# Opening of an eight-core attention and feed-forward kernel: x requested ahead of the weights, first Q and K a tile behind the transposes, V nine tiles behind, ones and squares early

## The chip, the cores and the metric

The kernel runs on the 8 cores of one Trainium2 chip. Each core computes one of the 8 elements of the batch (2048 x 1024), with all weights, and no core talks to another. A core has TensorE (PE), VectorE (DVE), ScalarE (ACT), GpSimd (POOL) and SyncE (SP), which only issues transfers; 16 DMA engines serve its queues. The metric is the device time of the slowest core in microseconds (us).

## The reference

Transformer layer, per batch element, with S = 2048, D = 1024, 16 heads of 64 and 3072 hidden units:

```python
x = x + layernorm(attn(layernorm(x), Wq, bq, Wk, bk, Wv, bv, Wo, bo))
x = x + layernorm(ffn(layernorm(x), w_gate, w_up, w_down))
# attn: q, k, v = x @ W + b, split into 16 heads; causal softmax(q k^T / 8) v; @ Wo + bo
# ffn: wg, wu, wd = int weights / 127; (silu(x wg^T) * (x wu^T)) wd^T
```

## The kernel before

Each engine has a program of its own (`pe_prog`, `act_prog`, `dve_prog`, `pool_prog`, `sp_prog`), and they meet at semaphores only; each executes in the order in which its program is written. x is cut into 16 row tiles of 128 (NJ); four tiles make a block of 512 columns of the transposed x. The kernel has an opening, an attention part over 8 pairs of heads, the output projection and the feed-forward. Everything behind the opening is ordered by `full_walk`, a generator that all engines read; the change does not touch it.

The opening, which ends with the first score matmul (L575):

- SP requests the x tiles (L1109) into ten buffers: tiles 0 to 2, then the bias of V (L1111), then it waits for `m_wv`, the landing of V's first weights (L1106), and requests tiles 3 to 9; tile j from 10 on waits until ScalarE has normalized tile j - 10 (L1108). All are 512 KB.
- POOL requests V's weights (L1008, `wv`, 128 x 4096, read as f32 and written as bf16) and the weights of Q and K for pair 0 (`wqk_load(0)`, L996, 128 x 2048). This goes through another queue (q0, software) than SP's (q1, hardware).
- DVE takes the statistics of a tile (L800 twice, L803), and from tile 3 on evicts V of the tile three behind (`v_out`, L814 and L815).
- POOL makes mean and 1/sigma of the tile (L1015, L972, L973, L974), then sets the ones columns of V's tile j (L1017), which the attention uses for the row sums. After all 16 tiles it squares Q and K of pair 0 (`square`, L990), four blocks each; before, at tile 12, it requests the weights of pair 1.
- ACT normalizes the tile to bf16 (L702), copies the transposes of the tile before out of PSUM (L707) and, at odd tiles from 5, adds the bias to the finished Q or K block (`qk0_out`, L694).
- PE transposes tile j (`head_t`, L516, 8 matmuls), computes V's first half for tile j - 1 (`head_v`, L464, 8 matmuls of 512 columns) and at odd j from 5 on a Q or K block of pair 0 (`head_qk`, L476, 8 matmuls of 512 columns). A block si needs tiles 4 si to 4 si + 3. V's second half belongs to the attention part.
- Behind the loop: the norms of Q and K (L489), V of the last tiles, and a bound for the exponent (L500, L509), on which the first exponential waits.

V of tile j goes to PSUM bank j % 4, the transposes to banks 4 and 5, Q and K to banks 6 and 7. `claim(b)` makes PE wait until the bank's last content is evicted.

Of the kernel before, what the change touches and what calls it, by code (L numbers as in the profile page):

```python
# [17 lines left out]
NB = S // 512  # L18
# [124 lines left out]
def post_walk():  # L143

    n = 0

    def wo(j):
        for h in range(2):
            for i in range(4):
                yield ("wo", j, h, i)  # L150
        yield ("lnz", j)
        yield ("lnx", j - 1)
        yield ("sq", j - 1)

    yield ("sq", 2)
    yield ("yn", 0)
    yield ("yn", 1)
    yield from wo(4)
    yield ("recip", 31)
    yield ("t2", 0)  # L160
    yield ("t2", 1)
    yield ("yn", 2)
    yield ("yn", 3)
    yield from wo(5)
    yield ("t2", 2)
    yield ("t2", 3)
    yield ("yn", 4)
    yield from wo(6)
    yield ("scale", 31)
    for j in range(7, NJ):  # L170
        yield ("t2", j - 3)
        yield ("yn", j - 2)
        yield from wo(j)
        yield ("gu", n)
        n += 1
    yield ("t2", NJ - 3)
    yield ("yn", NJ - 2)
    yield ("lnx", NJ - 1)
    yield ("sq", NJ - 1)
    yield ("gu", n)  # L180
    yield ("t2", NJ - 2)
    yield ("yn", NJ - 1)
    yield ("gu", n + 1)
    yield ("t2", NJ - 1)
    n += 2
    while n < len(GU_ORDER):
        yield ("gu", n)
        n += 1


def full_walk():

    for ev in attention_walk():
        if ev not in (("recip", 31), ("scale", 31)):
            yield ev
    yield from post_walk()


def build_program():
# [34 lines left out]
    s_v = sbuf("s_v", 24576, BF16, "v")  # L234
# [68 lines left out]
    m_vo = sem("v_ones")  # L303
# [143 lines left out]
    def pe_prog(pe):  # L447
# [79 lines left out]
        def head_v(j):  # L527
            pe.wait_ge(m_xc, j + 1)
            for i in range(4):
                v_piece(0, j, i, j % 4)  # L530
# [7 lines left out]
        pe.wait_ge(m_cst, 16)  # L538
        for j in range(NJ):
            head_t(j)  # L540
            if 1 <= j <= 13:
                head_v(j - 1)
            if j >= 5 and j % 2 == 1:
                head_qk("qk"[j // 2 % 2], j // 4 - 1)
        head_qk("q", 3)
        head_qk("k", 3)
        head_v(13)
        norms("q", 0, fbank())
        n["f"] += 1
        head_v(14)  # L550
        norms("k", 0, fbank())
        n["f"] += 1
        head_v(15)
        bound_row(0, fbank())
        n["f"] += 1
# [128 lines left out]
    def act_prog(act):  # L684
# [12 lines left out]
        for t in range(NJ + 1):  # L697
            if t < NJ:
                act.wait_ge(m_rs, t + 1)
                if t >= 2:  # L700
                    act.wait_ge(m_xt, t - 1)
                act.activation(xn_at(t), x0_at(t), AF.Identity, bias=lncell(t, 2),  # L702
                               scale=lncell(t, 1)).then_inc(m_xn, 1)
            if t >= 1:
                j = t - 1
                act.wait_ge(m_xt, j + 1)
                act.copy(xt_tile(j), bank(4 + j % 2).bitcast(BF16)[:, 0:1024].rearrange(  # L707
                    "p (c n) -> p c n", c=ND)).then_inc(m_xc, 1)
                if j >= 5 and j % 2 == 1:
                    qk0_out("qk"[j // 2 % 2], j // 4 - 1, (j - 5) // 2)  # L710
        qk0_out("q", 3, 6)
        qk0_out("k", 3, 7)

# [78 lines left out]
    def dve_prog(v):  # L792
# [47 lines left out]
        for t in range(NJ):  # L840
            v.wait_ge(m_xp[t % 10], 16 * (t // 10 + 1))
            if t >= 4:
                v.wait_ge(m_rs, t - 3)
            stats(x0_at(t), t)
            if t >= 3:
                if t == 3:
                    v.wait_ge(m_bv, 16)
                v_out(0, t - 3, (t - 3) % 4)
        v_out(0, 13, 1)
        norm_max("q", 0)  # L850
        fills[0] += 1
        v_out(0, 14, 2)
        norm_max("k", 0)
        fills[0] += 1
        v_out(0, 15, 3)
        bound_max(0)
        fills[0] += 1
# [104 lines left out]
    def pool_prog(g):  # L962
# [42 lines left out]
            g.dma_start(s_wdt[n["wd"]][:], dWd[n["wd"]]).then_inc(m_wd, 16)  # L1005
            n["wd"] += 1

        g.dma_start(s_wv[:], dWv[0]).then_inc(m_wv, 16)  # L1008
        wqk_load(0)
        g.wait_ge(m_ones, 1)  # L1010
        for j in range(NJ):
            g.wait_ge(m_var, j + 1)
            if j >= 4:
                g.wait_ge(m_xn, j - 3)
            step(g.tensor_copy(mx1[:, j:j + 1], mean_at(j)))  # L1015
            rsigma(j, lncell(j, 1), var_at(j), mean_at(j), EPS, lncell(j, 2), m_rs)
            g.memset(s_v[:, 1536 * j:1536 * (j + 1)].rearrange("p (a n) -> p a n", n=192)[:, :, 64:128],  # L1017
                     1.0).then_inc(m_vo, 1)
            if j == 12:
                wqk_load(1)  # L1020
        for si in range(NB):
            square("q", 0, si, si == 0)
            square("k", 0, si, False)
        wqk_load(2)
        g.wait_ge(m_vp, NJ)
# [76 lines left out]

    def sp_prog(sp):
        for j in range(NJ):
            if j == 3:
                sp.wait_ge(m_wv, 16)  # L1106
            if j >= 10:
                sp.wait_ge(m_xn, j - 9)  # L1108
            sp.dma_start(x0_at(j), dX[128 * j:128 * (j + 1), :]).then_inc(m_xp[j % 10], 16)  # L1109
            if j == 2:  # L1110
                sp.dma_start(s_bv[:], dBv).then_inc(m_bv, 16)  # L1111
        sp.dma_start(s_bo[:], dBo).then_inc(m_bo, 16)

# [104 lines left out]
```

## Time and profile before

| | |
|---|---|
| time, median of 2 runs | 1058.21 us (1057.96 to 1058.45) |
| the profiled execution's own time | 1059.57 us |
| its span on the slowest core (core 5) | 1058.0 us |
| spans of the 8 cores | 1051.6 to 1058.0 us |
| PE busy | 978.1 us (92% of the span) |
| ACT, DVE, POOL busy | 485.0, 379.6, 205.3 us |
| first score matmul of core 5 | 83.78 us |
| mean granted TensorE clock of core 5 | 0.990 |

The profile is of one execution, on its slowest core; the times of its rows are counted from the start of the span. PE is busy nearly throughout; the exception is the first 31 us of the opening.

### The profile page before, as it was taken

To read this page: it belongs to the slowest core of one execution; us is meant where nothing else is said; L and a number is where in the kernel's file an instruction comes from. 1 tells how busy PE (TensorE), PEld (TensorE's weight loads), DVE (VectorE), ACT (ScalarE), POOL (GpSimd) and SP (SyncE) were. 2 spreads that over 40 slices of the span, in tenths; PEclk is the share of its full clock that TensorE was granted. 3 is DMA by queue.
4 is the path that set the end of the run, shared out by engine and by line. 5 is a ranking of instruction groups with operands and counts; after the bars stand their busy time and mean duration, and the time that the engine had idled before them with its cause. 6 is when DMAs were issued, how large, how long until landed. Compare 5 with 4: busy or idle time off the path is not lost.

```text
span 1058.0 us, 16241 instructions; the slowest of 8 cores (1051.6 to 1058.0 us)
## 1 busy us (share of the span) xinstructions
PE 978.1 (92%) x4952; PEld 419.2 (40%) x4952; DVE 379.6 (36%) x713; ACT 485.0 (46%) x586; POOL 205.3 (19%) x401
## 2 busy tenths in 40 slices
PE   2899999999988989788899999999999999999996
PEld 1443333333333333233444444444444444444442
DVE  2634444444443444356566121221221222222222
ACT  2656777777788888976555311111111111010111
POOL 2562111111111111205544100000000000111110
PEclk9999999999999999999899999999999999999999
DMA  8614212020232111511932453333332220223321
GB/s 205 219 23 89 41 22 42 22 42 22 41 62 42 32 32 33 170 32 36 238 126 81 78 93 60 60 60 60 60 60 50 41 40 1 100 89 110 105 95 60
DMA packets 35057, 76.06 MB, mean 72 GB/s; under 512 B 12768, under 2 KB 12896, under 8 KB 34720
## 3 DMA queue, kind: packets, MB, share of 16 engines
q0 software_dynamic: 11728, 35.66, 18.4%
q1 hardware_dynamic: 22816, 39.20, 11.6%
q8 instruction: 45, 0.74, 0.3%
q14 instruction: 36, 0.29, 0.1%
q10 hardware_dynamic: 432, 0.17, 0.1%
HBM read 87.33 MB, written 14.94 MB: 97 GB/s over the span
## 4 chain that ended last, share of the span: by engine, by line
PE 80%; issue 6%; ACT 5%; DMA 4%; DVE 3%; POOL 2%; SPq 0%; ACTq 0%; POOLq 0%; DVEq 0%
PE ps L678 16%; PE ps L654 15%; PE ps L661 15%; PE ps L595 10%; PE ps L476 8%; PE ps L575 5%; PE ps L632 5%; PE ps L464 4%; ACT s_p L738 4%; DMA s_wv<-wv 2%; DVE s_small L800 1%; DMA den<-s_oab 1%; PE ps L516 1%; DMA s_x<-x 1%; DVE s_v L815 0%
## 5 line engine op out<-in xcount | busy, mean ns | idle before, releaser
L738 ACT ACTIVATE s_p<-ps,s_small 128x1024 bf16<-128x1024 f32 (+1 forms) x320 | 296.0, 985 | 82.0 <-PE ps L575 79.8
L654 PE MATMUL ps<-s_xt,s_gu 128*128 128x512 bf16 x768 | 181.4, 379 | 2.7 <-ACT s_stg L780 2.7
L661 PE MATMUL ps<-s_xt,s_gu 128*128 128x512 bf16 x768 | 181.4, 379 | 0.0
L780 ACT ACTIVATE s_stg<-ps 128x512 bf16<-128x512 f32 x96 | 57.2, 596 | 240.6 <-PE ps L654 240.6
L678 PE MATMUL ps<-s_wd,s_h 128*128 128x512 bf16 x768 | 165.9, 379 | 0.0
L950 DVE TENSOR_TENSOR s_h<-s_stg,ps 128x512 bf16<-128x512 bf16 x96 | 66.0, 687 | 262.1 <-PE ps L661 238.6
L595 PE MATMUL ps<-s_p,s_v 128*128 128x512 bf16 (+3 forms) x640 | 145.2, 349 | 4.4 <-DVE s_oab L900 2.2
L476 PE MATMUL ps<-s_xt,s_wqk 128*128 128x512 bf16 x512 | 129.7, 382 | 0.0
L575 PE MATMUL ps<-s_q,s_k 64*128 64x512 bf16 (+3 forms) x640 | 96.0, 350 | 22.9 <-ACT s_p L738 22.1
L654 PEld LDWEIGHTS ps<-s_xt,s_gu 128*128 128x128 bf16 x768 | 75.0, 98 | 92.9 <-issue 3.2
L661 PEld LDWEIGHTS ps<-s_xt,s_gu 128*128 128x128 bf16 x768 | 75.2, 98 | 90.6
L678 PEld LDWEIGHTS ps<-s_wd,s_h 128*128 128x128 bf16 x768 | 75.1, 98 | 90.6
L788 ACT ACTIVATE s_xs<-s_xs,s_small 128x1024 f32<-128x1024 f32 x16 | 18.4, 1148 | 152.7 <-POOL s_small L977 152.7
L595 PEld LDWEIGHTS ps<-s_p,s_v 128*128 128x128 bf16 x640 | 50.8, 97 | 82.0 <-issue 50.9
L464 PE MATMUL ps<-s_wv,s_xt 128*128 128x512 bf16 x256 | 65.7, 391 | 9.0 <-DVE s_v L815 4.7
L972 POOL TENSOR_SCALAR s_small<-s_small 128x1 f32<-128x1 f32 x48 | 22.9, 478 | 245.9 <-DVE s_small L803 243.2
L476 PEld LDWEIGHTS ps<-s_xt,s_wqk 128*128 128x128 bf16 x512 | 48.9, 98 | 52.4 <-issue 2.2
L990 POOL TENSOR_TENSOR s_q<-s_q 128x512 bf16<-128x512 bf16 x32 | 33.2, 1037 | 177.3 <-DVE s_q L877 176.6
L575 PEld LDWEIGHTS ps<-s_q,s_k 64*128 64x128 bf16 x640 | 25.9, 93 | 98.1 <-issue 96.7
L1002 POOL DMA_DIRECT2D s_gu<-wgu x24 | 13.0, 543 | 223.1 <-PE ps L661 222.5
L867 DVE TENSOR_TENSOR s_p<-s_p,s_cst 128x256 bf16<-128x256 bf16 x128 | 36.5, 301 | 51.2 <-ACT s_p L738 51.0
L990 POOL TENSOR_TENSOR s_q<-s_k 128x512 bf16<-128x512 bf16 x32 | 33.2, 1038 | 94.3 <-DVE s_k L877 93.4
(77 smaller groups left out, 696.1 us busy)
## 6 DMA issues: line engine op xcount, KB each, us to landing
s_gu<-wgu POOLq DMA_DIRECT2D x24, 512.0 KB, 5.4
s_xs<-x SPq DMA_DIRECT2D x16, 512.0 KB, 4.1
s_r<-inv SPq DMA_DIRECT2D x64, 128.0 KB, 3.4
y<-s_xs SPq DMA_DIRECT2D x16, 512.0 KB, 2.9
s_x<-x SPq DMA_DIRECT2D x12, 512.0 KB, 10.3
s_wd<-wd POOLq DMA_DIRECT2D x24, 256.0 KB, 6.0
s_wqk<-wqk POOLq DMA_DIRECT2D x8, 512.0 KB, 5.9
s_xb<-x POOLq DMA_DIRECT2D x8, 512.0 KB, 8.4
```

Source lines behind the costliest of these rows:

```text
L464: m = pe.matmul(bank(b), xt(j // 4, kc, 128 * (j % 4), 128), s_wv[:, 512 * kc:512 * (kc + 1)], start=(kc == 0), stop=(kc == ND - 1))
L476: m = pe.matmul(bank(b), wqk_at(c, w)[:, 128 * kc:128 * (kc + 1)], xt(si, kc, 0, 512), start=(kc == 0), stop=(kc == ND - 1))
L575: m = pe.matmul(bank(2 * (u % 2) + i)[:, 0:w], k_at(c)[64 * i:64 * i + 64, 128 * kt:128 * (kt + 1)], q_at(c)[64 * i:64 * i + 64, 512 * b + ...
L595: m = pe.matmul(bank(4 + i)[:, off:512], v_at(kt, c)[:, 64 * i:64 * i + 128], p_at(u)[:, 512 * i:512 * i + w], start=(u in GROUP_BEGIN), s ...
L632: m = pe.matmul(bank(b), q_at(c)[:, 128 * j:128 * (j + 1)], wo_at(c)[:, 512 * h:512 * (h + 1)], start=(c == 0), stop=(c == ND - 1))
L654: m = pe.matmul(bank(bg), s_gu[:, 2048 * (hc % 4) + 128 * kc: 2048 * (hc % 4) + 128 * (kc + 1)], xt(si, kc, 0, 512), start=(kc == 0), stop ...
L661: m = pe.matmul(bank(bg + 1), s_gu[:, 2048 * (hc % 4) + 1024 + 128 * kc: 2048 * (hc % 4) + 1024 + 128 * (kc + 1)], xt(si, kc, 0, 512), sta ...
L678: m = pe.matmul(bank(b), h_at(hc, 128 * j, 128), s_wdt[hc][:, 512 * h:512 * (h + 1)], start=(hc == 0), stop=(hc == NHC - 1))
L738: act.activation(dst, src, AF.Exp, bias=nB[:, c:c + 1], scale=QSCALE).then_inc(m_ex, 1)
L780: act.activation(s_stg[:, 512 * (k % 2):512 * (k % 2 + 1)], bank(bg), AF.Silu, bias=0.0, scale=1.0 / 127.0).then_inc(m_si, 1)
L950: v.tensor_tensor(h_at(hc, 512 * si, 512), s_stg[:, 512 * (k % 2):512 * (k % 2 + 1)], bank(bg + 1), ALU.mult).then_inc(m_h, 1)
L990: g.tensor_mul(s_q2[:, 2048 * (i % 2) + 512 * si:2048 * (i % 2) + 512 * (si + 1)], src, src).then_inc(m_sq, 1)
```

## The change

Six edits, all of the opening:

- SP requests all x tiles without the wait for V's weights, and the bias of V behind tile 8 instead of tile 2.
- POOL first sets the ones of tiles 0 to 7, requests the weights of Q and K behind tile 0's statistics and those of V behind tile 3's. The ones of tiles 8 to 15 stay in the loop. The squares of the first two blocks of Q and K go into the loop, at tiles 8, 9, 12 and 13; the weights of pair 1 are requested behind the loop.
- PE computes Q and K of block si at tiles 4 si + 4 and 4 si + 5 (`HEAD_QK`), before the V of the same tile; V stands nine tiles behind the transposes.
- ACT evicts those blocks at the same tiles.
- DVE evicts V eleven tiles behind the statistics; the rest follow behind the loop.
- At the end V of tile 13 and 14 stand one place later relative to the norms.

```diff
--- before.py
+++ after.py
@@ -196,6 +196,9 @@
     yield from post_walk()
 
 
+HEAD_QK = {4: ("q", 0), 5: ("k", 0), 8: ("q", 1), 9: ("k", 1), 12: ("q", 2), 13: ("k", 2)}
+
+
 def build_program():
     nc = bass.Bass("TRN2", target_bir_lowering=False)
 
@@ -538,18 +541,21 @@
         pe.wait_ge(m_cst, 16)
         for j in range(NJ):
             head_t(j)
-            if 1 <= j <= 13:
-                head_v(j - 1)
-            if j >= 5 and j % 2 == 1:
-                head_qk("qk"[j // 2 % 2], j // 4 - 1)
+            if j in HEAD_QK:
+                head_qk(*HEAD_QK[j])
+            if j >= 9:
+                head_v(j - 9)
         head_qk("q", 3)
+        head_v(7)
         head_qk("k", 3)
-        head_v(13)
+        for j in range(8, 13):
+            head_v(j)
         norms("q", 0, fbank())
         n["f"] += 1
-        head_v(14)
+        head_v(13)
         norms("k", 0, fbank())
         n["f"] += 1
+        head_v(14)
         head_v(15)
         bound_row(0, fbank())
         n["f"] += 1
@@ -706,8 +712,9 @@
                 act.wait_ge(m_xt, j + 1)
                 act.copy(xt_tile(j), bank(4 + j % 2).bitcast(BF16)[:, 0:1024].rearrange(
                     "p (c n) -> p c n", c=ND)).then_inc(m_xc, 1)
-                if j >= 5 and j % 2 == 1:
-                    qk0_out("qk"[j // 2 % 2], j // 4 - 1, (j - 5) // 2)
+                if j in HEAD_QK:
+                    w, si = HEAD_QK[j]
+                    qk0_out(w, si, 2 * si + (w == "k"))
         qk0_out("q", 3, 6)
         qk0_out("k", 3, 7)
 
@@ -842,16 +849,18 @@
             if t >= 4:
                 v.wait_ge(m_rs, t - 3)
             stats(x0_at(t), t)
-            if t >= 3:
-                if t == 3:
+            if t >= 11:
+                if t == 11:
                     v.wait_ge(m_bv, 16)
-                v_out(0, t - 3, (t - 3) % 4)
-        v_out(0, 13, 1)
+                v_out(0, t - 11, (t - 11) % 4)
+        for j in range(5, 13):
+            v_out(0, j, j % 4)
         norm_max("q", 0)
         fills[0] += 1
-        v_out(0, 14, 2)
+        v_out(0, 13, 1)
         norm_max("k", 0)
         fills[0] += 1
+        v_out(0, 14, 2)
         v_out(0, 15, 3)
         bound_max(0)
         fills[0] += 1
@@ -1005,8 +1014,12 @@
             g.dma_start(s_wdt[n["wd"]][:], dWd[n["wd"]]).then_inc(m_wd, 16)
             n["wd"] += 1
 
-        g.dma_start(s_wv[:], dWv[0]).then_inc(m_wv, 16)
-        wqk_load(0)
+        def v_ones(j):
+            g.memset(s_v[:, 1536 * j:1536 * (j + 1)].rearrange("p (a n) -> p a n", n=192)[:, :, 64:128],
+                     1.0).then_inc(m_vo, 1)
+
+        for j in range(8):
+            v_ones(j)
         g.wait_ge(m_ones, 1)
         for j in range(NJ):
             g.wait_ge(m_var, j + 1)
@@ -1014,12 +1027,19 @@
                 g.wait_ge(m_xn, j - 3)
             step(g.tensor_copy(mx1[:, j:j + 1], mean_at(j)))
             rsigma(j, lncell(j, 1), var_at(j), mean_at(j), EPS, lncell(j, 2), m_rs)
-            g.memset(s_v[:, 1536 * j:1536 * (j + 1)].rearrange("p (a n) -> p a n", n=192)[:, :, 64:128],
-                     1.0).then_inc(m_vo, 1)
-            if j == 12:
-                wqk_load(1)
-        for si in range(NB):
-            square("q", 0, si, si == 0)
+            if j == 0:
+                wqk_load(0)
+            if j == 3:
+                g.dma_start(s_wv[:], dWv[0]).then_inc(m_wv, 16)
+            if j >= 8:
+                v_ones(j)
+            if j in (8, 9):
+                square("qk"[j - 8], 0, 0, j == 8)
+            if j in (12, 13):
+                square("qk"[j - 12], 0, 1, False)
+        wqk_load(1)
+        for si in (2, 3):
+            square("q", 0, si, False)
             square("k", 0, si, False)
         wqk_load(2)
         g.wait_ge(m_vp, NJ)
@@ -1102,12 +1122,10 @@
 
     def sp_prog(sp):
         for j in range(NJ):
-            if j == 3:
-                sp.wait_ge(m_wv, 16)
             if j >= 10:
                 sp.wait_ge(m_xn, j - 9)
             sp.dma_start(x0_at(j), dX[128 * j:128 * (j + 1), :]).then_inc(m_xp[j % 10], 16)
-            if j == 2:
+            if j == 8:
                 sp.dma_start(s_bv[:], dBv).then_inc(m_bv, 16)
         sp.dma_start(s_bo[:], dBo).then_inc(m_bo, 16)
```

PE's list of instructions, the opening loop before the change, tiles 0 to 6 (L516 transposes, L464 V, L476 Q or K):

```order
L516 MATMUL ps<-s_cst_57,s_xn_54 128x128 x16
L464 MATMUL ps<-s_wv_48,s_xt_47 128x512 x8
L516 MATMUL ps<-s_cst_57,s_xn_54 128x128 x8
L464 MATMUL ps<-s_wv_48,s_xt_47 128x512 x8
L516 MATMUL ps<-s_cst_57,s_xn_54 128x128 x8
L464 MATMUL ps<-s_wv_48,s_xt_47 128x512 x8
```

And PE's list of the changed kernel from its start to tile 12 (L519 transposes, L467 V, L479 Q or K):

```order
L519 MATMUL ps<-s_cst_57,s_xn_54 128x128 x40
L479 MATMUL ps<-s_xt_47,s_wqk_46 128x512 x8
L519 MATMUL ps<-s_cst_57,s_xn_54 128x128 x8
L479 MATMUL ps<-s_xt_47,s_wqk_46 128x512 x8
L519 MATMUL ps<-s_cst_57,s_xn_54 128x128 x24
L479 MATMUL ps<-s_xt_47,s_wqk_46 128x512 x8
L519 MATMUL ps<-s_cst_57,s_xn_54 128x128 x8
L479 MATMUL ps<-s_xt_47,s_wqk_46 128x512 x8
L467 MATMUL ps<-s_wv_48,s_xt_47 128x512 x8
L519 MATMUL ps<-s_cst_57,s_xn_54 128x128 x8
L467 MATMUL ps<-s_wv_48,s_xt_47 128x512 x8
L519 MATMUL ps<-s_cst_57,s_xn_54 128x128 x8
```

Before, a V block stood behind nearly every tile's transposes. Now tiles 0 to 4 are transposed in a row (x40), Q0 and K0 follow tiles 4 and 5, tiles 6 to 8 come in a row (x24), and the first V stands behind tile 9.

POOL's list of the changed kernel, its end of tile 8 and the steps of tile 9 (L1018 ones, L999 square, L1028 to L983 mean and 1/sigma):

```order
L983 TENSOR_SCALAR s_small_60<-s_small_60 128x1
L1018 MEMSET s_v_43 128x8x64
L999 TENSOR_TENSOR s_q2_52<-s_q_44 128x512
L1028 COPY s_small_60<-s_small_60 128x1
L981 TENSOR_SCALAR s_small_60<-s_small_60 128x1
L982 TENSOR_TENSOR s_small_60<-s_small_60 128x1
L983 TENSOR_SCALAR s_small_60<-s_small_60 128x1
L1018 MEMSET s_v_43 128x8x64
L999 TENSOR_TENSOR s_q2_52<-s_k_45 128x512
```

Before, no square stood in the loop; now one stands between the steps of tiles 8 and 9, and one between those of tiles 9 and 10.

DVE's list of the changed kernel, the statistics of tile 11 (L807, L810), the first eviction of V (L821, L822) and the statistics of tile 12:

```order
L807 BN_STATS s_small_60<-s_x0_61 128x6 x2
L810 BN_AGGR s_small_60<-s_small_60 128x2
L821 TENSOR_TENSOR s_v_43<-ps,s_bv_55 128x4x64
L822 TENSOR_TENSOR s_v_43<-ps,s_bv_55 128x4x64
L807 BN_STATS s_small_60<-s_x0_61 128x6 x2
L810 BN_AGGR s_small_60<-s_small_60 128x2
```

Before, V of tile 8 stood in this place; now it is V of tile 0.

## Rows read from the trace of the kernel before

**Rows 1.** Chain of waits, first piece: start us, us, what
```profile
1.55 17.46 DMA s_wv<-wv
```

**Rows 2.** Timeline of PE: start us, us, line, operation, count, idle before and releaser
```profile
19.15 3.57 PE L464 MATMUL ps<-s_wv,s_xt 128*128 128x512 bf16 x8 [3.23 <-DMA s_wv<-wv]
...
25.28 1.89 PE L464 MATMUL ps<-s_wv,s_xt 128*128 128x512 bf16 x8 [0.40 <-ACT s_xt L707]
30.21 1.01 PE L516 MATMUL ps<-s_cst,s_xn 128*128 128x128 bf16 x8 [3.04 <-ACT s_xn L702]
...
57.15 1.89 PE L464 MATMUL ps<-s_wv,s_xt 128*128 128x512 bf16 x8 [0.51 <-DVE s_v L815]
...
60.60 0.61 PE L516 MATMUL ps<-s_cst,s_xn 128*128 128x128 bf16 x8
61.04 1.89 PE L464 MATMUL ps<-s_wv,s_xt 128*128 128x512 bf16 x8
...
69.60 0.61 PE L516 MATMUL ps<-s_cst,s_xn 128*128 128x128 bf16 x8 [1.61 <-ACT s_xn L702]
...
83.78 0.57 PE L575 MATMUL ps<-s_q,s_k 64*128 64x512 bf16 x4 [0.18 <-issue]
```

**Rows 3.** Timeline of DVE: statistics of tiles 0 to 3, an eviction of V
```profile
7.51 1.29 DVE L800 BATCH_NORM_STATS2 s_small<-s_x 128x6 f32<-128x512 f32 x2 [6.31 <-DMA s_x<-x]
...
9.59 1.29 DVE L800 BATCH_NORM_STATS2 s_small<-s_x 128x6 f32<-128x512 f32 x2 [0.48 <-DMA s_x<-x]
...
19.29 1.29 DVE L800 BATCH_NORM_STATS2 s_small<-s_x 128x6 f32<-128x512 f32 x2 [8.11 <-DMA s_x<-x]
...
25.23 1.29 DVE L800 BATCH_NORM_STATS2 s_small<-s_x 128x6 f32<-128x512 f32 x2 [4.33 <-DMA s_x<-x]
...
59.14 0.42 DVE L814 TENSOR_TENSOR s_v<-ps,s_bv 128x256 bf16<-128x256 f32 x1 [0.63 <-PE ps L464]
...
59.81 1.27 DVE L800 BATCH_NORM_STATS2 s_small<-s_x 128x6 f32<-128x512 f32 x2
```

**Rows 4.** Timeline of POOL: tile 3's first and last step, ones, square
```profile
26.96 0.18 POOL L1015 COPY s_small<-s_small 128x1 f32<-128x1 f32 x1 [3.75 <-DVE s_small L803]
...
28.42 0.26 POOL L974 TENSOR_SCALAR s_small<-s_small 128x1 f32<-128x1 f32 x1 [0.18 <-POOL s_small L973]
...
67.15 0.52 POOL L1017 MEMSET s_v<- 128x512 bf16 x1
67.64 1.04 POOL L990 TENSOR_TENSOR s_q<-s_q 128x512 bf16<-128x512 bf16 x1
```

**Rows 5.** Timeline of ACT: normalize (L702) and the eviction of Q (L694)
```profile
12.39 2.37 ACT L702 ACTIVATE s_xn<-s_x,s_small 128x1024 bf16<-128x1024 f32 x2
...
40.50 0.69 ACT L694 ACTIVATE s_q<-ps,s_small 128x512 bf16<-128x512 f32 x1
41.09 1.24 ACT L702 ACTIVATE s_xn<-s_xs,s_small 128x1024 bf16<-128x1024 f32 x1
...
43.11 1.25 ACT L702 ACTIVATE s_xn<-s_xs,s_small 128x1024 bf16<-128x1024 f32 x1
```

**Rows 6.** Window 30 to 31: busy time by engine, granted clock, DMA share, GB/s
```profile
30.00:31.00 1.00, 0.79 (x8) 0.77 (x8) 0.90 (x3) 0.97 (x2) 0.82 (x3) 0.50 0.97 254
```

**Rows 7.** DMA queues, 2 to 6 us: packets, MB, share of 16 engines
```profile
q1 hardware_dynamic: 162, 0.62, 58.2%
```

**Rows 8.** DMA queues, 6 to 8 us
```profile
q1 hardware_dynamic: 106, 0.40, 58.7%
```

**Rows 9.** DMA queues, 9 to 15 us
```profile
q0 software_dynamic: 90, 0.74, 74.0%
q1 hardware_dynamic: 91, 0.36, 23.9%
```

**Rows 10.** DMA queues, 16 to 19 us
```profile
q1 hardware_dynamic: 83, 0.29, 31.7%
```

**Rows 11.** DMA queues, 24 to 28 us
```profile
q1 hardware_dynamic: 378, 1.37, 104.3%
```

## The prediction

> **What bounds the kernel now.** Times are of core 5, the slowest and the one profiled. I read the timeline of each engine up to the first score matmul (83.78 us), since the lists of instructions are the same from there on; then the DMA queues in short windows, because the change moves transfers; the chain of waits last. T, Q, K and V with a number stand for TensorE's eight transposes of tile j and the eight matmuls of one Q, K or V block.
>
> The chain begins with one transfer, V's weights, 17.46 us long [rows 1]. TensorE's first V block waits for it until 19.15, and x is held too: tile 1 is there at 9.59, tile 2 only at 19.29 and tile 3 at 25.23 [rows 2, 3]. So the tenfold repeated step (statistics, GpSimd, ScalarE, transposes) begins in earnest at 25 us. From about 31 us TensorE is nearly the limit: two tiles cost 2 T, 2 V and one Q or K. V and the Q or K behind it take 3.45 us (57.15 to 60.60), so 1.73 each; T takes 0.44 (60.60 to 61.04) [rows 2]. What the opening still has to do on TensorE, 16 T and 24 blocks, is 16 x 0.44 + 24 x 1.73 = 48.6 us; it is over when the first score starts.
>
> **The change, step by step.** The new opening can only gain where TensorE's solid stretch starts sooner. V stands nine tiles behind, so hardly any of its 16 blocks can fill TensorE before T9: the sum hangs on when T8 and T9 run.
>
> *x up to the weights.* No weights compete at first, but they did not before either: x's queue moved 162 packets up to 6 us and 106 more up to 8, 268 in all [rows 7, 8], and V's weights show no row of their own in the first of these windows. A tile is 128 packets (a row of x each), so tile 1 was through at 7.8 and counted as landed at 9.59, 1.8 later. I keep 7.51 for tile 0 and 268 packets at 8.0. Alone, x moves 378 packets in 4 us, 94.5 per us, 1.35 us a tile [rows 11].
>
> *wqk.* It is now requested behind tile 0's last GpSimd step. From the start of a tile's statistics to that step's end is 3.45 us (25.23 to 28.68) [rows 3, 4]: 7.51 + 3.45 = 11.0. The delay to its first packet is bounded by nothing and by the more than 4 us that V's weights took at the start (requested 1.55, none by 6 us) [rows 1, 7]; I take 1.5, since the queue is no longer starting up: 12.5. By then x has 268 + 4.5 x 94.5 = 693 packets. While wqk moved, x got 83 packets in 3 us, 27.7 per us [rows 10]; if the two queues alternate, wqk's 128 packets last 4.6 us: 17.1 us, x at 821.
>
> *V's weights.* Requested behind tile 3's last step: GpSimd does 1.72 a tile without the ones (26.96 to 28.68) [rows 4] and issues wqk in 0.56, so 11.0 + 0.6 + 3 x 1.72 = 16.7; packets from 18.2, x at 925. Then 90 packets of V's weights against 91 of x in 6 us [rows 9]: 15 per us, so 8.4 us in which x gets one tile: 26.6 us, 1053. Tile 8 needs 1152, so it is through at 27.7 and lands at 29.5. The wait that the edit removes from SP's queue comes back inside the DMA queues.
>
> *T8 and T9.* Start of statistics to transposes is 4.98 us (25.23 to 30.21) [rows 2, 3]: T8 at 34.5. GpSimd now has tile 8's ones (0.49, 67.15 to 67.64) and a square (1.0) between the steps of tiles 8 and 9 [rows 4], so T9 is not before 29.5 + 3.45 + 0.49 + 1.0 + 1.72 + 1.53 (28.68 to 30.21) = 37.7. The third price is the clock. Before T8 TensorE has only T6 and T7 for several us. In the trace V0, after 3.23 idle, took 3.57 us, twice the usual 1.89, and T3 after 3.04 idle took 1.01 against 0.61, where the granted clock was 0.50, 1.2 GHz; but V1, after only 0.40 idle, ran in 1.89 [rows 2, 6]. At half clock T8 and Q1 cost 0.88 + 3.46 and T9 comes at 38.8. I take the middle, 38.2, and 0.4 for the rest of the slow stretch in K1. V0 starts at 38.2 + 0.44 + 1.73 + 0.4 = 40.8.
>
> The Trainium skill ("TensorE: Matmul & The Clock Gate", Part 1: The HAM clock gate) says that the throttled state is the default and that activity releases it, which speaks for half clock on every thin stretch. By that alone the opening would end 0.6 us later than in my sum, and with full clock from T8 on it would end 0.9 earlier.
>
> *A new wait.* VectorE now evicts V0 between the statistics of tiles 11 and 12, and queued behind it are tile 12's statistics, on which GpSimd, ScalarE and T12 depend. From V0's start: 1.89 to its end, 0.10 to the eviction (59.04 to 59.14), 0.67 for its two halves (59.14 to 59.81), 4.98 to the transposes: 7.64 us [rows 2, 3]. TensorE has V0, T10, V1, T11, V2 in that time, 3 x 1.73 + 2 x 0.44 = 6.07. So it idles 1.6 us, and T12 runs at 48.4. The same loop for tiles 13 to 15 has K and Q blocks in it and comes out even.
>
> *T12 to the first score.* Before, T15 to the first score, 14.18 us (69.60 to 83.78), holds T, 3 Q or K, 3 V, the norms and the bound [rows 2]. Now 3 more T, 1 more Q or K and 10 more V stand in it: 14.18 + 1.3 + 11 x 1.73 = 34.5. First score: 82.9 against 83.78, **0.9 us sooner**.
>
> *Edits at no cost.* The eight early memsets (0.5 us each) end before 5.5 us and lie beside the wait for tile 0 (7.51); without that cover they would add up to 4 us. Moving two pairs of squares forward matters at T9 only, as counted. V14 and V15 behind the second norms leave the tail as it is. The bias for V lands behind tile 8, some 12 us ahead of its first use. The later wqk(1) and wqk(2) have over 20 us.
>
> The profiled run took 1059.57 us for a span of 1058.0 and stands 1.4 above the median of 1058.21. The sum moves the start of everything behind by 0.9, in the profile and in the median: 1057.3.
>
> **The rivals.**
>
> *B, x is not slowed: faster.* If the weights hardly hold x, ScalarE sets the pace. It starts tile 0 at 12.39 and needs 2.02 a tile (41.09 to 43.11) and 0.59 for each of Q0 and K0 (40.50 to 41.09) [rows 5]: tile 8 at 12.39 + 16.16 + 1.18 = 29.7, T8 at 31.1, 3.4 sooner. T9, not held by tile 8 any more, follows 3.8 behind T8 at the same half and half clock: 34.9. The rest is as above: 79.6, 4.2 gained, 1054.0. For it: a late first packet of the weights would let most tiles pass first. Against it: the packets alternated one to one. It decides once tile 8 lands before 26.
>
> The Trainium skill ("DMA: Bandwidth & Descriptors", Anatomy of one DMA — SWDGE (gpsimd) path) fits a transfer as about 2.0 us plus its bytes over 436 GB/s. By that V's weights (1 MB) would take 4.4 us from request to landing instead of my 11 and more, and tile 8 would come early enough for B.
>
> *C, the weights hold x longer: slower.* Tile 2 took 9.7 us behind tile 1 (9.59 to 19.29) [rows 3], more than my 8.4. With 1.3 more for V's weights, 0.7 more in proportion for wqk and a landing 0.4 later, tile 8 lands at 31.9, and T8, T9 and all behind them move 2.4: first score 85.3, 1.5 later than now, 1059.7. The turning point is a landing of tile 8 at 30.4. For it: the measured 9.7. Against it: part of that went to uneven DMA engines, which a queue of ten tiles may even out.
>
> **How the numbers follow.** Forecast (gain of 0 to 2) 0.50, at 1057.3, with its own range of 1056.0 to 1058.4 (clock full or half, tile 8 half a us either way); B 0.25; C 0.25. The range for 8 in 10 reaches to both: 1054.0 to 1059.8. A measurement of this kernel can tell 2% from no change, 21 us; the largest case moves 4 to 6 us, so within 2% has 0.98, faster and slower 0.01 each.
>
> **What the profile after would show.** Right: x lands in the gaps counted, about one tile in 8 us while V's weights move, tile 8 near 29.5; Q1 slower than 1.89; T9 near 38; an idle stretch of TensorE of 1 to 2 us ahead of T12, released through ScalarE's tile 12; no other idle from there to the bound; first score near 83. Wrong: T8 before 32 (B) or after 36.5 (C); no idle ahead of T12; or a first score that moves while the end doesn't, which would mean that a stage behind the opening absorbs it.

## The result, and the profile after

| | before | after |
|---|---|---|
| time, median | 1058.71 us (21 runs, from 1056.37) | 1063.46 us (22 runs, from 1059.75) |
| ratio of the two | | 1.0037, 95% interval 1.0026 to 1.0047 |
| profiled execution | 1059.57 us, span 1058.0 | 1065.08 us, span 1063.5 |
| first score, core 5 / mean of 8 cores | 83.78 / 83.1 | 88.09 / 85.85 |
| time behind the first score, mean of 8 cores | 971.4 | 973.0 |

The change makes the kernel slower, by 3.9 us by the ratio. The medians are over all runs; the ratio is over those in which no die was held at a lower clock (means 1059.0 and 1062.9). 0.4% is less than the 2% that the prediction said a measurement could tell, but the interval leaves 1 out. The forecast was 1057.3, and 1063.46 lies above the range. Core 5 is again the slowest and the profiled one. In the fences below L519 is the transposes, L479 Q and K, L467 V, L581 the first score, L807 the statistics.

Timeline of DVE after (start us, us, what; against [rows 3]):

```profile
7.41 1.29 DVE L807 BATCH_NORM_STATS2 s_small<-s_x 128x6 f32<-128x512 f32 x2 [6.22 <-DMA s_x<-x]
9.58 1.28 DVE L807 BATCH_NORM_STATS2 s_small<-s_x 128x6 f32<-128x512 f32 x2 [0.57 <-DMA s_x<-x]
...
31.31 1.29 DVE L807 BATCH_NORM_STATS2 s_small<-s_xs 128x6 f32<-128x512 f32 x2 [2.33 <-DMA s_xs<-x]
...
45.59 0.42 DVE L821 TENSOR_TENSOR s_v<-ps,s_bv 128x256 bf16<-128x256 f32 x1 [6.56 <-PE ps L467]
...
46.26 1.27 DVE L807 BATCH_NORM_STATS2 s_small<-s_x 128x6 f32<-128x512 f32 x2
```

31.31 is tile 8, forecast for 29.5. The last two rows are V0's eviction and, behind it, tile 12's statistics: the wait that the prediction described is there. Timeline of PE after, against [rows 2]:

```profile
32.43 1.01 PE L519 MATMUL ps<-s_cst,s_xn 128*128 128x128 bf16 x8 [4.24 <-ACT s_xn L708]
36.35 1.01 PE L519 MATMUL ps<-s_cst,s_xn 128*128 128x128 bf16 x8 [2.91 <-ACT s_xn L708]
37.46 3.57 PE L479 MATMUL ps<-s_xt,s_wqk 128*128 128x512 bf16 x8
40.83 1.06 PE L519 MATMUL ps<-s_cst,s_xn 128*128 128x128 bf16 x8
41.68 2.07 PE L479 MATMUL ps<-s_xt,s_wqk 128*128 128x512 bf16 x8
43.59 1.89 PE L467 MATMUL ps<-s_wv,s_xt 128*128 128x512 bf16 x8
...
51.30 0.61 PE L519 MATMUL ps<-s_cst,s_xn 128*128 128x128 bf16 x8 [1.47 <-ACT s_xn L708]
52.41 3.49 PE L479 MATMUL ps<-s_xt,s_wqk 128*128 128x512 bf16 x8 [0.50 <-ACT s_xt L713]
...
88.09 0.57 PE L581 MATMUL ps<-s_q,s_k 64*128 64x512 bf16 x4 [0.18 <-issue]
```

In order: T7, T8, Q1, T9, K1, V0; T12 with its wait, Q2; the first score. Q1 and, on this core, Q2 take nearly twice the usual 1.89. The windows of the same core (busy time by engine, granted clock, DMA share, GB/s; [rows 6]) show why: the clock is 0.50, which is 1.2 GHz, from 32 until 42 us, so from ahead of T7 on, and again at 53 to 55.

```profile
31.00:32.00 1.00, 0.00 (x0) 0.00 (x0) 0.69 (x2) 0.96 (x1) 0.00 (x0) 0.90 1.08 397
32.00:33.00 1.00, 0.57 (x6) 0.60 (x7) 0.80 (x2) 1.00 (x2) 0.00 (x0) 0.50 1.01 373
...
36.00:37.00 1.00, 0.65 (x7) 0.68 (x8) 1.00 (x2) 1.00 (x2) 0.69 (x4) 0.50 0.95 336
...
38.00:42.00 4.00, 4.00 (x17) 1.92 (x15) 0.92 (x3) 3.01 (x4) 3.36 (x9) 0.50 0.98 315
42.00:43.00 1.00, 1.00 (x6) 0.45 (x5) 0.00 (x0) 1.00 (x2) 0.68 (x3) 0.98 0.48 197
...
53.00:55.00 2.00, 2.00 (x6) 0.67 (x5) 0.00 (x0) 1.95 (x2) 1.72 (x4) 0.50 0.00 0
```

The DMA queues after, in three windows (15 to 16, 19 to 26 and 0 to 27 us; packets, MB, share), against [rows 7 to 11]:

```profile
q1 hardware_dynamic: 87, 0.31, 93.0%
q0 software_dynamic: 4, 0.02, 11.7%
...
q0 software_dynamic: 136, 0.80, 65.7%
q1 hardware_dynamic: 223, 0.79, 36.5%
...
q1 hardware_dynamic: 1295, 4.74, 57.2%
q0 software_dynamic: 239, 1.30, 27.8%
```

In the first window the first four packets of the weights of Q and K appear; up to 15 there are none. GpSimd's timeline has their issue at 11.11 and that of V's weights at 17.20, and the list of transfers gives the time from issue to landing (last number), so V's weights land at 31.0:

```profile
11.11 0.78 POOL L1005 DMA_DIRECT2D s_wqk<-wqk  x1 [0.22 <-issue]
...
17.20 0.63 POOL L1033 DMA_DIRECT2D s_wv<-wv  x1 [0.16 <-issue]
```

```profile
s_wv<-wv POOLq DMA_DIRECT2D x1, 1024.0 KB, 13.8
...
s_wqk<-wqk POOLq DMA_DIRECT2D x1, 512.0 KB, 10.8
```

### The profile page after: what moved, and what is told of

Read it like the earlier page. It is cut to its first block, busy times and chain, and to the rows that moved or that the text cites. A ratio compares the mean times of both kernels' runs of the same rounds, so it can differ in the third digit from the quotient of the medians.

```text
span 1063.5 us, 16240 instructions; the slowest of 8 cores (1056.1 to 1063.5 us)
## 1 busy us (share of the span) xinstructions
PE 983.2 (92%) x4952; PEld 422.1 (40%) x4952; DVE 381.8 (36%) x713; ACT 485.3 (46%) x586; POOL 205.6 (19%) x401
## 4 chain that ended last, share of the span: by engine, by line
PE 81%; ACT 6%; issue 6%; DMA 3%; DVE 2%; POOL 2%; SPq 1%; ACTq 0%; POOLq 0%; DVEq 0%
PE ps L684 16%; PE ps L660 15%; PE ps L667 15%; PE ps L601 10%; PE ps L479 9%; PE ps L581 6%; PE ps L638 5%; ACT s_p L745 5%; PE ps L467 5%; DMA s_xs<-x 2%; PE ps L519 1%; DVE s_small L807 1%; SPq L1127 0%; POOL s_q L999 0%; POOL s_small L981 0%
## 5 line engine op out<-in xcount | busy, mean ns | idle before, releaser
L745 ACT ACTIVATE s_p<-ps,s_small 128x1024 bf16<-128x1024 f32 (+1 forms) x320 | 296.0, 985 | 83.3 <-PE ps L581 81.1
L479 PE MATMUL ps<-s_xt,s_wqk 128*128 128x512 bf16 x512 | 135.1, 394 | 0.6 <-ACT s_xt L713 0.5
L581 PE MATMUL ps<-s_q,s_k 64*128 64x512 bf16 (+3 forms) x640 | 96.5, 351 | 23.8 <-ACT s_p L745 22.9
L479 PEld LDWEIGHTS ps<-s_xt,s_wqk 128*128 128x128 bf16 x512 | 49.8, 101 | 55.8 <-issue 9.4
L999 POOL TENSOR_TENSOR s_q<-s_q 128x512 bf16<-128x512 bf16 x32 | 33.5, 1047 | 182.3 <-DVE s_q L886 178.8
L581 PEld LDWEIGHTS ps<-s_q,s_k 64*128 64x128 bf16 x640 | 25.9, 93 | 99.0 <-issue 97.6
L467 PE MATMUL ps<-s_wv,s_xt 128*128 128x512 bf16 x256 | 62.3, 379 | 3.1 <-DVE s_v L822 3.1
L519 PE MATMUL ps<-s_cst,s_xn 128*128 128x128 bf16 x256 | 23.5, 246 | 32.5 <-ACT s_xn L708 25.8
```

Of the source, the lines that this page charges most:

```text
L467: m = pe.matmul(bank(b), xt(j // 4, kc, 128 * (j % 4), 128), s_wv[:, 512 * kc:512 * (kc + 1)], start=(kc == 0), stop=(kc == ND - 1))
L479: m = pe.matmul(bank(b), wqk_at(c, w)[:, 128 * kc:128 * (kc + 1)], xt(si, kc, 0, 512), start=(kc == 0), stop=(kc == ND - 1))
L581: m = pe.matmul(bank(2 * (u % 2) + i)[:, 0:w], k_at(c)[64 * i:64 * i + 64, 128 * kt:128 * (kt + 1)], q_at(c)[64 * i:64 * i + 64, 512 * b + ...
L745: act.activation(dst, src, AF.Exp, bias=nB[:, c:c + 1], scale=QSCALE).then_inc(m_ex, 1)
```

## Experiments

The table has means over the 8 cores of each profiled execution, in us: when tile 8's statistics start, when V0 starts, the time from there to the first score, when the first score starts (in brackets on the latest core), and the time behind it. Each row is one execution; the three with the opening as in after (after, after_again, f) differ among themselves by 0.5 in the first score. Ratios are to the kernel before, with a 95% interval.

| | tile 8 | V0 | V0 to score | first score (to) | behind |
|---|---|---|---|---|---|
| before | 38.6 | 17.6 | | 83.1 (84.1) | 971.4 |
| after | 30.5 | 42.5 | 43.3 | 85.9 (88.1) | 973.0 |
| after_again | 30.5 | 42.3 | 43.1 | 85.4 (87.2) | 971.8 |
| a_evict13 | 31.4 | 43.1 | 40.6 | 83.7 (85.5) | 972.7 |
| b_wv_tile6 | 25.3 | 39.9 | 43.3 | 83.2 (84.5) | 972.1 |
| c_both | 25.4 | 40.4 | 40.6 | 81.0 (83.7) | 971.2 |
| d_keep_busy | 31.5 | 42.8 | 43.4 | 86.2 (89.1) | 972.1 |
| f_squares_behind | 30.7 | 42.3 | 43.1 | 85.4 (89.1) | 971.5 |
| i_squares_and_busy | 30.9 | 42.1 | 43.2 | 85.3 (87.1) | 971.5 |
| h_queue_started | 32.3 | 44.2 | 43.1 | 87.3 (90.1) | 971.4 |
| e_before_no_hold | 38.3 | 17.6 | | 82.8 (83.7) | 970.7 |
| g_v_six_behind | 30.6 | 32.1 | 46.3 | 78.4 (81.1) | 970.6 |
| j_v0_behind_t6 | 30.7 | 31.0 | 47.0 | 78.1 (79.0) | 971.8 |

**a_evict13: take the new wait away.** VectorE evicts V thirteen tiles behind the statistics instead of eleven, so tile 12's statistics stand ahead of V0's eviction.

```diff
-            if t >= 11:
-                if t == 11:
+            if t >= 13:
+                if t == 13:
                     v.wait_ge(m_bv, 16)
-                v_out(0, t - 11, (t - 11) % 4)
-        for j in range(5, 13):
+                v_out(0, t - 13, (t - 13) % 4)
+        for j in range(3, 13):
```

> The changed kernel with one edit: VectorE evicts V thirteen tiles behind the statistics instead of eleven, so that the statistics of tiles 12 and 13 stand ahead of the first eviction. Theory (the new wait): T12's idle of 1.5 us goes, Q2's wait of 0.5 behind the copy of tile 11 with it, and with no idle stretch there Q2 runs at full clock (3.49 to 1.89 us on the two cores where it was slow). First score of the slowest core from 88.1 to about 84.4, ratio to the kernel before about 1.000 (from 1.0037). Rival (the idle is set by TensorE's own order or by ScalarE): the idle stays ahead of T12 or moves to T13 or T14, first score stays above 87, ratio 1.003 or more.

Measured: ratio 1.0017 (1.0006 to 1.0028). From V0 to the first score it is 40.6 us on every core, 2.7 less than after. The timeline of PE on its slowest core, T12 and Q2, has no idle time and no half clock:

```profile
50.94 0.61 PE L519 MATMUL ps<-s_cst,s_xn 128*128 128x128 bf16 x8
51.38 1.89 PE L479 MATMUL ps<-s_xt,s_wqk 128*128 128x512 bf16 x8
```

So the eviction of V0 ahead of tile 12's statistics costs 2.7, more than the 1.6 forecast. Counted from start to start, V2 to T12 is 3.36 in after (47.94 to 51.30) and 1.73 here; that is the forecast wait. T12 to Q2 is 1.11 instead of 0.44, since Q2 waits for the copy of tile 11's transposes, which ScalarE does only behind the normalization of tile 12. These two make the 2.3 that six cores lost; on the other two Q2 at half clock adds 1.6 (a mean of 0.4).

**b_wv_tile6: let x pass first.** V's weights are requested behind tile 6's statistics instead of tile 3's.

```diff
-            if j == 3:
+            if j == 6:
                 g.dma_start(s_wv[:], dWv[0]).then_inc(m_wv, 16)
```

> The changed kernel with one edit: V's weights are requested behind GpSimd's step of tile 6 instead of tile 3. Theory (the weights' packets alternate with x's and hold x): tile 8 lands near 25 us instead of 31.3, T8 near 32.5 instead of 36.35, V0 near 39 instead of 43.6, and the first score near 83.5 instead of 88.1; tiles 10 and 11 are held instead, but by less than TensorE's backlog. Ratio to the kernel before about 0.9995. Rival (x is slow for another reason, memory or the number of requests in flight): tile 8 lands at 30 or later, first score stays near 88, ratio 1.0035. Second rival (V0 now waits for its weights): V0 after 41 with TensorE idle ahead of it, first score near 86.

Measured: ratio 1.0016 (1.0007 to 1.0026). Tile 8's statistics start at 24.2 to 26.3, 5.3 sooner on the mean. The first score gains only 2.7 of it, for two reasons. On core 7 tile 8 waits 8 us between its statistics at 24.68 and T8 at 32.57, with ScalarE busy without a break from 23.92 on, so ScalarE holds T8 then. It is that late because tile 5, held beside the weights of Q and K, came only at 19.90. And on six of the eight cores V0 now waits for V's weights, for 0.26 to 1.40, which is the second rival in part. PE on core 0:

```profile
38.19 1.89 PE L467 MATMUL ps<-s_wv,s_xt 128*128 128x512 bf16 x8 [1.40 <-DMA s_wv<-wv]
```

Rival B's condition holds here on seven cores (tile 8 before 26), and on core 5 the first score is at 82.89 (0.33 of it a wait for V's weights) where the sum for B gave 79.6.

**c_both: a and b together.** Its diff is those two.

> The changed kernel with both edits: V's weights requested behind tile 6, V evicted thirteen tiles behind. Theory: the two add up, since one moves V0 and the other takes 1.5 to 3.8 us out behind it: first score near 80 us, 3.8 sooner than before the change, ratio 0.9965. Rival (with V0 sooner the late tiles 10 to 13 or ScalarE become the limit): first score 82 or later, TensorE idle ahead of T10 to T13, ratio 0.9985 or more.

Measured: ratio 0.9974 (0.9948 to 1.0001), median 1057.59. First score 81.0, 4.9 sooner than after; a alone gave 2.2 and b alone 2.7. The two costs stand in different stretches and add up; without both the changed opening is 2.1 ahead of the old one. The interval of the time just includes no change. On seven cores V0 waits for V's weights (0.31 to 2.25), so b's edit goes too far for this order.

**d_keep_busy: the price of the clock.** TensorE gets matmuls whose results nobody reads, in the idle time ahead of T7 and T8. The work of the kernel is all done.

```diff
         for j in range(NJ):
             head_t(j)
+            if j in (6, 7):
+                for k in range(12 if j == 6 else 9):
+                    pe.matmul(bank(k % 4), xt(0, k % 8, 0, 128), xt(0, k % 8, 0, 512),
+                              start=True, stop=True)
```

> The changed kernel with extra work: 12 matmuls of 512 columns behind T6 and 9 behind T7, on data that is there, into banks that are free, read by nothing. Theory (the clock fell in the thin stretch ahead of T8): Q1 runs in 1.89 us instead of 3.57, T9 comes at 39.8 to 40 (tile 9's own step) instead of 40.83, V0 near 42.1 instead of 43.59, first score near 86.5, ratio 1.0023. Rival (the clock is half there whatever TensorE does, or the loss is elsewhere): Q1 stays above 3 us, the extra work delays T8 by about 1 us, first score 88 to 89, ratio 1.004 to 1.005.

Measured: ratio 1.0027 (1.0013 to 1.0040). Q1 takes 1.67 to 1.89 on six of the eight cores. From tile 8's statistics to V0 it is 11.3 instead of 12.0 (11.8 in after_again), so the half clock costs 0.5 to 0.7 on the mean and not the 1.7 of Q1's own lengthening. Tile 8 was a microsecond later in this execution, and the first score came no sooner. The extra matmuls have a price too: on core 2 T7 was late, and they held T8 until 37.96. Timeline of PE on core 1, from T8 to V0:

```profile
38.36 0.61 PE L519 MATMUL ps<-s_cst,s_xn 128*128 128x128 bf16 x8 [1.08 <-ACT s_xn L712]
39.47 1.89 PE L479 MATMUL ps<-s_xt,s_wqk 128*128 128x512 bf16 x8 [0.50 <-ACT s_xt L717]
42.21 0.61 PE L519 MATMUL ps<-s_cst,s_xn 128*128 128x128 bf16 x8 [0.86 <-ACT s_xn L712]
42.70 1.89 PE L479 MATMUL ps<-s_xt,s_wqk 128*128 128x512 bf16 x8
44.43 1.89 PE L467 MATMUL ps<-s_wv,s_xt 128*128 128x512 bf16 x8
```

With the faster Q1, T9 waits 0.86 for tile 9. The saved time is lost there.

**f_squares_behind and i_squares_and_busy: is it GpSimd's square that holds tile 9?** f has all squares behind GpSimd's loop; i has that and d's extra matmuls.

```diff
-            if j in (8, 9):
-                square("qk"[j - 8], 0, 0, j == 8)
-            if j in (12, 13):
-                square("qk"[j - 12], 0, 1, False)
         wqk_load(1)
-        for si in (2, 3):
-            square("q", 0, si, False)
+        for si in range(NB):
+            square("q", 0, si, si == 0)
```

> The changed kernel with one part undone: all eight squares behind the loop, as before. Theory (T9 is set by Q1 at half clock, and T12's GpSimd steps wait for tile 12's statistics, so the squares in the loop cost nothing): V0 about 12 us behind tile 8's landing as in the changed kernel, V0 to first score 42.9, ratio 1.0037. Rival (the squares delay tile 9): V0 1 us or more sooner behind tile 8, ratio 1.0025 or less.

> This is the changed kernel with f_squares_behind's edit (all of GpSimd's squares of chunk 0 behind its loop over tiles) and d_keep_busy's edit (12 and 9 extra matmuls behind the transposes of tiles 6 and 7, whose results nobody reads) together. In d the half clock was gone (Q1 at 1.89 on six of eight cores) but T9 then waited for tile 9's statistics work on GpSimd (0.86 us on core 1); in f the squares were out of the way but the clock was half, and nothing was gained. Theory (the half clock and the squares in GpSimd's loop stand in front of the same moment, each hidden by the other): with both gone T9 starts right behind Q1, tile 8's statistics to V0 take 10.0 to 10.7 us (after: 12.0 mean, d: 11.3, f: 11.6), and the first scores' mean is 84 to 85 (85.85 after). Rival: tile 9's path through VectorE, GpSimd and ScalarE holds T9 whatever GpSimd's squares do; tile 8 to V0 stays at 11.3 as in d.

Measured: f 1.0055 (1.0042 to 1.0069, from 4 runs), with the first score at 85.4 as in after_again and tile 8 to V0 11.6; why its time lies above that of after was not followed. i 1.0022 (1.0012 to 1.0033), tile 8 to V0 11.3 as in d, with Q1 at full clock on five of eight cores. My theory for i (10.0 to 10.7) fell, its rival holds: the squares cost nothing at this place that these profiles could tell. Timeline of PE for i on core 0:

```profile
36.97 1.89 PE L479 MATMUL ps<-s_xt,s_wqk 128*128 128x512 bf16 x8 [0.50 <-ACT s_xt L717]
40.20 0.61 PE L519 MATMUL ps<-s_cst,s_xn 128*128 128x128 bf16 x8 [1.35 <-ACT s_xn L712]
```

T9 waits here without any square ahead of it: tile 9's statistics began only at 34.84, 4.0 behind tile 8's (30.80), and it takes its own way through VectorE, GpSimd and ScalarE. What makes T9 late is the spacing of the tiles: tile 9's statistics start 3.5 behind tile 8's on the mean of the cores, in i as in after.

**e_before_no_hold: the kernel before, with the wait for V's weights taken out of SP's queue.**

```diff
-            if j == 3:
-                sp.wait_ge(m_wv, 16)
```

> The kernel before with one edit: SyncE does not wait for V's weights before tile 3; all else as it was (weights first, V one behind). Theory (the DMA queues share the bytes, the wait in SP's queue only gave V's weights their turn sooner): V's weights land later than 19 us and V0 starts later, tile 3 lands a few us sooner, and the first score stays within 1.5 us of 83.8; ratio 0.999 to 1.001. Rival (the held x was what made the opening long): tile 3 near 21, first score near 80, ratio 0.9965.

Measured: ratio 1.0002 (0.9991 to 1.0013), first score 82.8 against 83.1. Tile 8 comes 0.4 sooner only. Without SP's wait, tiles 2 and 3 still start at 18.75 and 24.17 on core 5 (19.29 and 25.23 before): V's weights keep x back in the DMA queues as SP's wait did, so removing the wait alone brings nothing.

**h_queue_started: the late first packet.** The packets of the weights of Q and K began 4 to 5 us behind their request, where I had taken 1.5. Here the bias of the output projection is requested first through GpSimd's queue, so that the queue has been used by 11 us.

```diff
+        g.dma_start(s_bo[:], dBo).then_inc(m_bo, 16)
...
-        sp.dma_start(s_bo[:], dBo).then_inc(m_bo, 16)
```

> The changed kernel with the bias bo (512 KB) requested first of all through GpSimd's queue instead of last through SyncE's. Theory (the 4.8 us from the request of wqk to its first packet are the software queue's first use): now bo's first packet comes 4 to 5 us behind its request, and wqk's 1 to 2 us behind its own. Rival (the delay comes from the full hardware queue in front): wqk's first packet still 4 us or more behind the request. The time may go either way by 1 us, as 0.5 MB more of x's early bandwidth is taken.

Measured once, with a profile (1066.05 us; tile 8 and the first score come later than in after, with half a MB more ahead of them): the weights of Q and K are issued at 10.97, and the windows 14 to 15 and 15 to 16 us of its DMA queues read

```profile
q1 hardware_dynamic: 84, 0.31, 91.0%
...
q1 hardware_dynamic: 68, 0.25, 98.1%
q0 software_dynamic: 6, 0.02, 14.4%
```

so the first packets come 4 us or more behind the request again. It is not the queue's first use. The bias, requested at 1.56, had no packet before 7 either. In the kernel before, a request at 56.94, when x's queue was empty, had its first packet at 58.2. A full hardware queue on the same engines would explain the difference; no run varied the depth of that queue, so this is argued and not shown.

**g_v_six_behind and j_v0_behind_t6: V sooner.** V's weights are there from 31.0, and between then and T8 TensorE idles 1.43 (to T7, 32.43) and 2.91. g puts V0 and V1 behind T7 and keeps V six tiles behind; j moves V0 on to T6.

```diff
# g, against the changed kernel
-            if j >= 9:
-                head_v(j - 9)
+            if j == 7:
+                head_v(0)
+                head_v(1)
+            if j >= 8:
+                head_v(j - 6)
...
-        head_v(7)
+        head_v(10)
# j, against g
-            if j == 7:
-                head_v(0)
-                head_v(1)
+            if j in (6, 7):
+                head_v(j - 6)
```

> The changed kernel with one edit on TensorE: V0 and V1 directly behind T7, then V six tiles behind instead of nine. V's weights are there at 31 us, and TensorE stands idle from T6 to T8. Theory (V too far behind leaves that stretch empty and cold): V0 near 33 us, TensorE solid from there, Q1 in 1.89, no idle ahead of T12 since V0 is evicted early, first score near 78.5 to 80, ratio 0.9955 to 0.997. Rival (x or ScalarE can't feed T8 to T15 at that pace): idle of several us ahead of T8 to T12, first score 82 or later, ratio 0.999 or more.

> This is g_v_six_behind with V's first four groups written behind tile 6's transposes and the next four behind tile 7's, instead of all eight behind tile 7's. In g TensorE waited for tile 7's normalization on every core (5.08 us on core 1, 1.91 on core 5) although V's weights were there from about 31. Theory (TensorE has work without a break from V's first matmul to the first score, 46 us in g, and what moves the first score is when that stretch begins): on core 1, V0 starts at 31 to 32 rather than 35.1 and the first score comes about 2 us earlier (one group of V, 2.16 us, is done inside the wait); the mean of the first scores is 77.5 to 78.4 (g: 78.4), the slowest core's 79 (g: 81.1), ratio to the kernel before 0.995 to 0.998. Rival: V's weights land behind tile 7 on most cores, so V0 waits for them and holds tile 7's transposes; the first scores stay at 78.4 or are later, ratio as g's 0.9976 or above.

Measured: g 0.9976 (0.9959 to 0.9993), median 1057.62; j **0.9956 (0.9940 to 0.9972)**, median 1055.30. The first score is at 78.4 and 78.1, over 7 us ahead of after and about 5 ahead of before, with tile 8 no sooner than after (30.6 and 30.7). Q1 takes 1.89 on every core and nothing idles ahead of T12, since V0 is long finished when VectorE comes to evict it. PE of j on its slowest core (2), V0, T7, V1, T8, Q1:

```profile
31.03 2.73 PE L467 MATMUL ps<-s_wv,s_xt 128*128 128x512 bf16 x8 [2.58 <-DMA s_wv<-wv]
33.56 1.06 PE L519 MATMUL ps<-s_cst,s_xn 128*128 128x128 bf16 x8
34.41 2.35 PE L467 MATMUL ps<-s_wv,s_xt 128*128 128x512 bf16 x8
36.60 0.61 PE L519 MATMUL ps<-s_cst,s_xn 128*128 128x128 bf16 x8
37.05 1.89 PE L479 MATMUL ps<-s_xt,s_wqk 128*128 128x512 bf16 x7
```

On this core TensorE has no gap from V0 on but the one at the bound. On five of the eight cores of j it still waits for tile 8, and for the copy behind it, as on core 1:

```profile
36.82 0.61 PE L519 MATMUL ps<-s_cst,s_xn 128*128 128x128 bf16 x8 [1.21 <-ACT s_xn L710]
```

Behind T8 and Q1 nothing waits up to the bound, and with V in this place the opening ends 46 to 47 us behind V0. The profiles of g and j differ by 0.3 in the first score and the intervals of their ratios overlap, so what j adds to g shows on the late cores alone. My theory for j gave a mean of 77.5 to 78.4 and 79 for the slowest core (79.0 measured, 81.1 in g). On core 5, where after reached the first score at 88.09, g has it at 77.33, 10.8 sooner: the 4.3 of idle time since 31.0, 2.7 for T8, Q1, T9 and K1 at half clock (0.40 + 1.68 + 0.45 + 0.18), and 3.6 for the wait at T12 and Q2's half clock (1.47 + 0.50 + 1.60) make 10.6. In g core 1 waited 5.08 for tile 7 and started V0 at 35.08; in j it starts at 31.55.

**after_again: is the later part slower too?** In the profiled execution of after 7 of 8 cores ran at half clock for a stretch between 490 and 510 us, before only 3 of 8, and the time behind the first score was 1.6 longer.

> The changed kernel once more, on the chip of the two runs beside it, with a second profile. If the loss against the kernel before comes from the opening alone, as the spans of all cores over many runs say (mean of the cores 1057.6 us against 1054.8, a difference of 2.8 where the profiles' first scores differ by 2.75), the first scores' mean is 85.9 within 0.5 again, and the time behind the first score lies within 1 us of the kernel before's 971.5 on the mean of the cores. If the later part is slower too, that time is 973 again and more cores show half clock between 490 and 510 us than in the profile of before (3 of 8).

Measured: ratio 1.0028 (1.0013 to 1.0043); first score 85.4, and 971.8 behind it, against 971.4 in before. The later part is not slower beyond that; the half clock is there on 4 of 8 cores this time, so which cores get it changes from one execution to the next. Over all runs of this round a core took 1057.2 on the mean against 1054.3 before, 2.9 more, where the first scores differ by 2.3 and 2.7 in the two profiles. The slowest core, the metric, lost 3.3. The loss is in the opening.

## Why the prediction was wrong

The mechanism was seen and most of its signs came: tile 8 behind V's weights, a slow Q1, an idle stretch ahead of T12 released through ScalarE's tile 12. The sum gave a first score of 82.9 on core 5; it was 88.09. By its steps:

- **x up to the weights: right in time, wrong in count.** Tiles 0 and 1 started at 7.41 and 9.58, as I had kept them from the kernel before (7.51 and 9.59). But "a tile is 128 packets" was wrong. x, two biases: 18 transfers of 512 KB show 2592 packets in both kernels, 144 each. Tile 8 needs 1296, not 1152.
- **The weights' delay: 1.5 said, over 4 measured.** More of x went ahead of them: 998 packets by 17.1 against 821.
- **The time in which V's weights move: near in its end, by luck.** x got 223 packets in 7 us beside them, 32 per us where I had 15. The rate and the number of packets that tile 8 needs were both taken too low, and the errors cancel: tile 8's 1296 packets were through at 27.1 (27.7 said).
- **The landing: 1.8 said, 4.2 measured** (27.1 to 31.31). This is the first step whose error was left in the sum. The 1.8 was read from tile 1 of the kernel before with the wrong count; by 144 packets a tile it is 1.9 for tile 0 there and 0.8 for tile 1, both ahead of most of the weights' packets. In after, x's queue moved 85 packets in the 3 us from 27 to 30, beside V's weights, which landed at 31.0. Core 5 thus got tile 8 1.8 late, beyond the 30.4 that I had named as the turning point of rival C; the mean of the cores (30.5) lies on it.
- **Tile 8's statistics to V0: 11.3 said, 12.3 on core 5.** T8 was 5.04 behind the statistics (4.98 said). The middle between full and half clock was the wrong choice: the clock was half from ahead of T7 through T9 and into K1. d puts its net price at 0.5 to 0.7 on the mean of the cores. The Trainium skill ("TensorE: Matmul & The Clock Gate", Part 1: The HAM clock gate) was cited for half clock on every thin stretch; for T8 and Q1 the trace agrees, all eight cores ran Q1 in over 3 us; at T12, behind 1.47 idle, six of eight kept full clock. The delay for the square at T9, 1.5 in my bound, did not show (f and i).
- **The new wait: V0 to T12 7.64 said, 7.71 measured.** Right, and so is its idle time, 1.47 for 1.6.
- **T12 to the first score: 34.5 said, 36.8 measured.** Not counted were the copy behind tile 12's normalization, on all cores, and Q2 at half clock on two of them. The V0 to score stretch is 42.9 on six cores, 0.8 above the sum.

So the steps that failed are the landing, the half clock behind tile 8 taken at its middle, and, at T12, the wait for the copy and Q2's half clock, which the sum had at nothing. 1.8 + 1.0 + 0.1 + 2.3 is the 5.2 by which core 5 missed; the span adds 1.2 behind the first score, where single cores of one profile differ by 6 (969.2 to 975.4 in after). Rival C was the nearest (85.3, 1059.7), with the right mechanism, but its price too small, since it left the steps behind tile 8 as they were. B did not happen, and b shows that even with its condition true the change would have gained less than said: ScalarE's late work and the new wait remain, and V0 comes to wait for its weights. The fit in the Trainium skill that spoke for B ("DMA: Bandwidth & Descriptors", Anatomy of one DMA — SWDGE (gpsimd) path) gave V's weights 4.4 us; they took 13.8 from request to landing, beside x.

The larger error is one of framing. All my terms follow tile 8, and I kept V nine tiles behind as given. g and j leave tile 8 where it is and gain 7 us over after: what decides is when TensorE's unbroken work begins, and work for the gap existed. The change loses because it puts all V blocks, which before began at 17.6, behind T9, and then lets TensorE wait twice, for tile 8 and for tile 12. What the runs leave open is why the first packets and the landing came so late.

## What to carry to other kernels

When an order is changed to hide transfers, ask for each engine gap left in it which work is already possible there; a lag between producer and consumer (V nine tiles behind) costs as much as a late tile. An in-order engine that takes a result of TensorE between two steps of the input path puts TensorE's own work into that path: look for what stands behind each eviction. Take a landing time from a transfer that shares its engines with the same neighbours, and count a transfer's packets over a whole stretch before dividing by them.

## What the hardware showed

- A 512 KB transfer to 128 rows is 144 packets in the records (2592 for 18). The Trainium skill ("DMA: Bandwidth & Descriptors", Why a DMA increments its semaphore by 16 and not by 1) says that each of the engines ends its part with a write of its own to the semaphore; 128 + 16 agrees.
- By the count of x's packets in after, tile 0 was through 1.8 us ahead of its statistics and tile 2 2.1 (the 144th and 432nd packets by 5.6 and 9.8), both while x was alone, and tile 8 4.2 with the software queue active. If a landing waits for the last of the 16 engines, uneven engines would give this, and so would the weights that still moved; the runs here don't separate the two.
- A request on GpSimd's queue had its first packet after some 1.3 us with x's queue empty, and after 4 us or more with x's tiles in it.
- On core 5 TensorE's granted clock fell to 0.50 at about 31.8, within an idle stretch of 4.24 us, and stayed there over T7, 2.91 us more of idle, T8, Q1 and T9 until 42. It fell once more behind waits of 1.47 and 0.50 around T12, but there on two of eight cores only.
